# Side work of a scan segment moved to other units of its pipeline, the token transposes two segments ahead

### Which function is being tuned?

```python
def _L0_ffn_ref(x, ...):                    # macaron half: three cycles of a coupling net on x
    ...
    for _ in range(NUM_CYCLES):
        tf = _coupling_net(out, ...)
        coupling = BASE_COUPLING + adaptive_range * (0.7 * gf + 0.3 * tf - 0.5) * 2.0
        out = out + coupling * _twist(out)
    return out
def _L0_attn_ref(resid, norm_w, skip_w, in_w, conv_w, conv_b, wd1, wd2, wd2_b, wB, wC, A_log, W_D, out_w):
    xn = resid * jax.lax.rsqrt(jnp.mean(resid * resid, axis=-1, keepdims=True) + eps) * norm_w
    skip = jnp.einsum('bld,ed->ble', xn, skip_w)
    x = jnp.einsum('bld,ed->ble', xn, in_w)
    ...
    x = jax.nn.silu(xc)                     # xc: causal convolution of x over 4 tokens, plus conv_b
    delta = jax.nn.softplus(jnp.einsum('blr,er->ble', jnp.einsum('ble,re->blr', x, wd1), wd2) + wd2_b)
    Bm = jnp.einsum('ble,ne->bln', x, wB)
    Cm = jnp.einsum('ble,ne->bln', x, wC)
    A = -jnp.exp(A_log)
    def step(h, inp):
        xt, dt, bt, ct = inp
        h = jnp.exp(dt[:, :, None] * A) * h + (dt * xt)[:, :, None] * bt[:, None, :]
        y = jnp.einsum('ben,bn->be', h, ct)
        return (h, y)
    ...
    y = jnp.swapaxes(ys, 0, 1) + W_D * x
    y = y * jax.nn.silu(skip)
    return resid + jnp.einsum('ble,de->bld', y, out_w)
x = L0_attn_resid                            # (4, 1024, 256), float32; inner width 512, 16 states
x = x + 0.5 * _L0_ffn_ref(_layernorm(x), ...)
x = x + _L0_attn_ref(_layernorm(x), ...)
x = x + 0.5 * _L0_ffn_ref(_layernorm(x), ...)
```

### Which lines change?

Within a segment's 32 units, the input projection, convolution, x projection and step sizes of the next segment move to earlier units. The output projection of the segment before moves on TensorE from units 2 and 3 to 6 and 7, its copy on ScalarE from units 4 and 5 to 9 and 10, and its addition on GpSimd from 7 and 8 to 13 and 14. The transposes of tokens, with the normalisation before and the scaled copy after, move to units 23 to 29 and are done for the segment after the next; the loops of ScalarE and TensorE start one segment earlier for that. The gates' units shift by up to three. No operation is added or taken away.

```diff
@@ -594,32 +594,32 @@
     PLACES = {
-        "turn": ((0,), (1,)),
-        "out": ((2, 2), (3, 3)),
-        "in": ((5, 5), (6, 6), (7, 7), (8, 8)),
-        "xproj": ((12, 12),),
-        "skip": ((9, 9), (10, 10), (19, 19), (20, 20)),
-        "dt": ((15,), (16,), (17,), (18,)),
+        "in": ((0, 0), (1, 1), (3, 3), (4, 4)),
+        "out": ((6, 6), (7, 7)),
+        "xproj": ((10, 10),),
+        "skip": ((11, 11), (14, 14), (19, 19), (20, 20)),
+        "dt": ((13,), (15,), (16,), (17,)),
+        "turn": ((24,), (25,)),
     }
     AT = {
-        "xn_tok": (0, 1),
-        "xn": (2, 3),
-        "out_there": (4, 5),
-        "z": (6, 9),
-        "acc": (7, 8, 9, 10),
-        "silu": (11, 11, 11, 11),
-        "proj": (14,),
-        "tanh_s": (12, 12, 21, 22),
-        "step": (17, 18, 19, 20),
-        "softplus": (23,),
-        "conv": (6, 7, 8, 9),
-        "gate": (12, 12, 20, 21),
+        "acc": (2, 3, 5, 6),
+        "silu": (8, 8, 8, 8),
+        "out_there": (9, 10),
+        "proj": (12,),
+        "tanh_s": (13, 16, 21, 22),
+        "step": (15, 17, 18, 19),
+        "softplus": (20,),
+        "xn_tok": (23, 24),
+        "xn": (26, 27),
+        "z": (28, 29),
+        "conv": (2, 3, 5, 6),
+        "gate": (12, 15, 20, 21),
         "finish": (1, 17),
-        "dx": (26, 28),
-        "out_add": (7, 8),
+        "dx": (23, 24),
+        "out_add": (13, 14),
     }
     def due(k, kind):
@@ -630,7 +630,10 @@
         return 0 <= i < SEGS
     def prep(i):
-        return i + 1 < SEGS
+        return 0 <= i + 1 < SEGS
+
+    def turns(i):
+        return 0 <= i + 2 < SEGS
     def puts_out(i):
         return i >= 1
@@ -645,7 +648,7 @@
         return K - pool_before(K)
     def exists(i, kind):
-        return {"out": puts_out(i), "skip": core(i)}.get(kind, prep(i))
+        return {"out": puts_out(i), "skip": core(i), "turn": turns(i)}.get(kind, prep(i))
     def bank_name(i, kind, c, index):
@@ -654,7 +657,7 @@
         return "work", index % 2
     PLAN = []
-    for i in range(-1, SEGS + 1):
+    for i in range(-2, SEGS + 1):
         here = [(at, kind, c, part) for kind in PLACES if exists(i, kind)
                 for c, ats in enumerate(PLACES[kind]) for part, at in enumerate(ats)]
         order = list(PLACES)
@@ -672,7 +675,7 @@
         i, kind, c = use
         p = i + 1
-        return {"turn": ("xn", 2 * p + c + 1), "out": ("out_there", 2 * (i - 1) + c + 1), "in": ("conv", KE * p + c + 1),
+        return {"turn": ("xn", 2 * p + c + 3), "out": ("out_there", 2 * (i - 1) + c + 1), "in": ("conv", KE * p + c + 1),
                 "xproj": ("proj", p + 1), "dt": ("step", KE * p + c + 1), "skip": ("gated", KE * i + c + 1)}[kind]
     with ExitStack() as ctx:
@@ -811,9 +814,8 @@
                                               ACT.Identity, scale=scale[:, at:at + 1], bias=bias[:, at:at + 1])
                 op.then_inc(S[signal], 1)
-            def prepare(i, k):
-                p = i + 1
-                ph = p % 2
+            def turn(i, k):
+                p = i + 2
                 for g in due(k, "xn_tok"):
                     if g == 0 and p == 0:
                         act.wait_ge(S["rstd"], 6)
@@ -822,11 +824,15 @@
                     b = work_there((i, "turn", c))
                     for d in range(KD):
                         o = W128["norm"][0] + d
-                        op = nc.scalar.activation(xn[:, ph, d, c * 2 * P:(c + 1) * 2 * P],
+                        op = nc.scalar.activation(xn[:, p % 2, d, c * 2 * P:(c + 1) * 2 * P],
                                                   b[:, d * 2 * P:(d + 1) * 2 * P], ACT.Copy, scale=w128[:, o:o + 1])
                     op.then_inc(S["xn"], 1)
                 for g in due(k, "z"):
                     standardise(p, g, None, scale_z, shift, "z")
+
+            def prepare(i, k):
+                p = i + 1
+                ph = p % 2
                 for c in due(k, "acc"):
                     b = work_there((i, "in", c))
                     if c == 0 and i > 0:
@@ -869,7 +875,7 @@
                 act.wait_ge(S["gated"], i * KE)
                 nc.scalar.activation(th[:, c, :], b, ACT.Copy).then_inc(S["out_there"], 1)
-            for K in range(-UNITS, TOTAL + UNITS):
+            for K in range(-2 * UNITS, TOTAL + UNITS):
                 i, k = K // UNITS, K % UNITS
                 if 0 <= K - 2 < TOTAL and (K - 2) // UNITS % 2 == 0:
                     keep_carry(K - 2)
@@ -882,6 +888,8 @@
                     prepare(i, k)
                 for c in due(k, "tanh_s") if core(i) else ():
                     gate_half(i, c)
+                if turns(i):
+                    turn(i, k)
         @block.gpsimd
         def _(pool):
@@ -1077,7 +1085,7 @@
                     signal, count = released(former(use))
                     pe.wait_ge(S[signal], count)
                 if kind == "turn":
-                    pe.wait_ge(S["xn_tok"], 2 * p + c + 1)
+                    pe.wait_ge(S["xn_tok"], 2 * (i + 2) + c + 1)
                     for d in range(KD):
                         for t in range(2):
                             op = nc.tensor.transpose(b[:, (2 * d + t) * P:(2 * d + t + 1) * P],
```

### Where does the old version spend its time?

The page is one execution under the profiler, slowest core; times in us unless marked ns, Lnnn a source line. Parts: engine busy times, 40 slices in busy tenths (PEclk is TensorE's granted clock), DMA queues, the critical chain, the costliest instruction groups (busy, mean ns, idle before and its releaser), DMA issues. The chain is left out here.

```text
span 1409.5 us, 10889 instructions
## 1 busy us (share of the span) xinstructions
PE 1152.2 (82%) x2880; PEld 493.8 (35%) x2880; DVE 1151.5 (82%) x1628; ACT 736.5 (52%) x1267; POOL 872.8 (62%) x390
## 2 busy tenths in 40 slices
PE   3999975677779787887879878787987877799997
PEld 2444332223423242342324324232432432444433
DVE  4656584799989979989997988999799899765646
ACT  2554425666464556655555655555566444355442
POOL 0000000989978997997898889789889999000000
PEclk9999987899999999989999999997999989999998
DMA  5000001345424434443443434344344453000001
GB/s 194 0 1 1 0 0 27 141 161 165 153 98 144 173 106 143 146 149 120 138 162 120 151 128 143 117 151 150 119 151 149 150 177 107 0 0 0 31 30 60
DMA packets 46940, 146.47 MB, mean 104 GB/s; under 512 B 4448, under 2 KB 13280, under 8 KB 46880
## 3 DMA queue, kind: packets, MB, share of 16 engines
q1 hardware_dynamic: 46384, 144.96, 30.9%
q10 hardware_dynamic: 496, 0.82, 0.2%
HBM read 141.05 MB, written 4.72 MB: 103 GB/s over the span
## 5 line engine op out<-in xcount | busy, mean ns | idle before, releaser
L897 POOL TENSOR_TENSOR m_u<-m_dx,m_brow 128x1024 f32<-128x1024 f32 x256 | 598.6, 2369 | 22.3 <-DVE m_a_bank L980 22.3
L1126 PE MATMUL m_y_bank<-m_hc,ident 128*128 128x512 f32 x640 | 340.9, 662 | 114.1 <-DVE m_hc L992 113.9
L788 ACT ACTIVATE m_a_bank<-m_delta,m_negA 128x512 f32<-128x512 f32 x512 | 334.4, 683 | 148.1 <-DVE m_hc L992 100.9
L909 POOL TENSOR_TENSOR m_hc_pool<-m_hid,m_crow 128x1024 f32<-128x1024 f32 x96 | 227.0, 2364 | 57.8 <-DVE m_hid L980 57.3
L1126 PEld LDWEIGHTS m_y_bank<-m_hc,ident 128*128 128x128 f32 x640 | 124.1, 206 | 318.5 <-DVE m_hc L992 194.0
L980 DVE TENSOR_TENSOR_SCAN m_a_bank<-m_a_bank,m_carry,m_u 128x512 f32<-128x512 f32 x160 | 196.1, 1271 | 10.9 <-ACT m_a_bank L788 10.9
L992 DVE TENSOR_TENSOR m_hc<-m_a_bank,m_crow 128x512 f32<-128x512 f32 x320 | 202.5, 673 | 0.0
L980 DVE TENSOR_TENSOR_SCAN m_a_bank<-m_a_bank,m_u 128x512 f32<-128x512 f32 x160 | 186.4, 1210 | 11.8 <-ACT m_a_bank L788 10.6
L918 POOL TENSOR_TENSOR m_dx<-m_delta,m_x 128x1024 f32<-128x1024 f32 x16 | 37.7, 2357 | 247.0 <-ACT m_delta L857 247.0
L1126 PE MATMUL m_y_bank<-m_hc_pool,ident 128*128 128x512 f32 x384 | 186.1, 607 | 3.3 <-POOL m_hc_pool L909 3.3
L333 PE MATMUL f_bank<-f_state,w 128*128 128x512 f32 x384 | 181.8, 603 | 0.0
(11 more groups left out here) (111 smaller groups left out, 1117.8 us busy)
## 6 DMA issues: line engine op xcount, KB each, us to landing
m_brow<-bc_rows SPq DMA_DIRECT2D x128, 512.0 KB, 4.9
m_crow<-bc_rows SPq DMA_DIRECT2D x128, 512.0 KB, 4.0
x_tok<-x_in SPq DMA_DIRECT2D x4, 1024.0 KB, 8.5
out<-x_tok SPq DMA_DIRECT2D x3, 1024.0 KB, 4.4
w<-w_in SPq DMA_DIRECT2D x1, 1024.0 KB, 11.9
out<-x_tok SPq DMA_DIRECT2D x2, 512.0 KB, 3.0
w<-w_in SPq DMA_DIRECT2D x1, 750.0 KB, 10.4
w<-w_in ACTq DMA_DIRECT2D x1, 512.0 KB, 5.9
```

What stands on the lines that cost most here:

```text
L788: nc.scalar.activation(a_bank[K % 2][:, j, :], delta[:, i % 2, c, :], ACT.Exp, scale=negA[:, c, n:n + 1]).then_inc(S["a"], 1)
L897: nc.gpsimd.tensor_tensor(u[:, K % U_RING, :, :], dx[:, i % 2, 2 * q:2 * q + 2, :], brow[:, K // 2 % ROW_RING, K % 2, :].unsqueeze(1).to_b ...
L909: nc.gpsimd.tensor_tensor(hc_pool[:, before % POOL_RING, :, :], hid[:, before % POOL_RING, :, :], crow[:, K // 2 % ROW_RING, K % 2, :].uns ...
L1126: op = nc.tensor.matmul(y_bank[:, j, :], ident[:, :], source[:, before % ring, j, :], start=False, stop=K % PASS == PASS - 1)
```

### How long did it take before?

| | |
|---|---|
| time, median of 3 | 1413.06 us (1411.75 to 1414.44) |
| profiled execution: time, span | 1411.41 us, 1409.5 us |
| TensorE busy (share of the span) | 1152.2 us (82%) |
| VectorE busy | 1151.5 us (82%) |
| ScalarE busy | 736.5 us (52%) |
| GpSimd busy | 872.8 us (62%), all of it in the scan |
| mean granted clock of TensorE | 0.937 |

### What did the forecast say?

The prediction took VectorE to bound the scan stage, with GpSimd close behind. It summed 46 - 4 - 8 = 34 us saved, giving 1379 us, with a range of 1364 to 1398 us.

### Did it help?

Change in run time: -2.4%.

The changed kernel takes 1378.14 us (median of 4 runs, 1376.2 to 1379.75), the kernel before 1412.40 us: ratio 0.9756, 95% interval 0.9738 to 0.9774. The prediction was 1379 us. The profiled execution of the changed kernel is the slowest of its four (1379.75 us).

A forecast was written before the change was run, and what follows sets the result against it.

The forecast's parts named there:

- What bounds the stage: Scan stage, 250 to 1190 us: VectorE bounds it, busy 869.2 us, idle about 66 us after its first scan, nearly all behind ScalarE.
- The main term: VectorE's waits at scans and first convolution go: 4.3 us in seven segments and 2.7 us in six, 46 us.
- The reason behind it: ScalarE stands 6.67 us at the output projection's copy, making decays late; the projection's and copy's new units remove this.
- Given back at the start: Second segment's transposes stand on ScalarE between last step sizes and first decays: some 7 us, partly hidden, 4 us counted.
- New waits on GpSimd's inputs: Shortened scan stage: GpSimd busy over 95%, so 8 us allowed for new waits on its inputs.
- The gate: VectorE's waits at the gate, 10.7 us, left as they are, though the first tanh must await GpSimd's output addition.
- the way to the other side: At the first tanh: late output addition stalls ScalarE as long as the copy did, decays slip, 1418 us; slower chance 0.06.

### Why was the prediction right, and which of its terms were not?

**What bounds the stage.** The prediction took VectorE as the bound of the scan stage, with about 66 us of idle time behind ScalarE. That held: VectorE had 63.6 us of waits after its first scan, of which 60.3 named ScalarE (from 250 to 1190 us), and after the change it has 30.8, all of them at the gate.

**The main term, 46 us, held: 49.6 us.** VectorE's waits for decays (31.4 us) and for the convolution's input (18.2 us) went to nothing. The prediction multiplied the 4.3 + 2.7 us of one segment by seven and six segments, which was close.

**The reason behind it was half of the cause.** The prediction blamed ScalarE, which stands 6.67 us at the copy of the output projection with its decays behind it, and credited the projection's and the copy's new places; it gave the input projection's new place no part. With the copy alone one unit later the kernel before took 1410.97 us instead of 1412.81 (its median over the 25 runs made beside these variants): the decays came in time (31.4 to 3.0 us of waits), and the convolution waited instead (18.2 to 46.3 us). The delay comes from TensorE: behind the last gating product it has the feed-through (the products of W_D with x), 3.6 us for each half of the output projection and the sums to do before the input projection, and the convolution needs that. **The main cause of the gain is that the input projection now stands ahead of the output projection, and the copy of the output far enough behind it that ScalarE finds it done: 49.6 us of VectorE's waits go.** With one of the two missing the gain is gone: the later copy alone left 49.3 of the 49.6 us, and the changed kernel with the copies only one unit behind the output projection (units 7 and 8) took 1412.25 us, no faster than before, since in one segment ScalarE stood 5.61 and 4.30 us at them and in six of seven segments one scan waited over 4 us. That the copy needs three units, as the change gives it, is not shown: the kernel before has two, and in the changed kernel's trace both halves of the output projection are done 0.5 us or more before ScalarE reaches the units where copies two units behind would stand. What made two units too few in the kernel before is then that the output projection came right behind the feed-through on TensorE; this is argued from the traces, and no run tested it. Turning the tokens two segments ahead is what makes the order possible and gains nothing alone (1414.27 us against 1412.81).

**Given back at the start, 4 us forecast, 1.1 us found.** From the softplus to the first scan all kernels with the old transposes take 9.0 us, all with the new ones 10.05. The first scan came 3.1 us later in the profiled execution; the other 2.0 us stood ahead of the softplus and are the clock's, below. The moved work takes 6.2 us on ScalarE (250.28 to 256.43), where the prediction counted some 7.

**New waits on GpSimd's inputs, 8 us forecast: this step failed.** GpSimd is busy 94% of the shortened stage, close to the 95% forecast, but VectorE's 3.3 us of waits for its products went to zero. A high busy share alone brought no waits.

**The gate, 10.7 us left as it was: this is the term that was mis-sized most.** It measured 30.8 us. The 22.0 us at the first gates of the segments, where the kernel before had no wait, have two causes. One is the late addition on GpSimd, which the prediction named as the way to the other side; it came true in full in the last segment alone, where ScalarE stood 7.30 us and VectorE 6.37. With the addition two units sooner 10.0 of the 22.0 us went and the time fell by 8.1 us to 1370.02. The other the prediction did not see: ScalarE stands some 4 us at the copy of the x projection, all four of whose products TensorE makes at unit 10, two units ahead of the copy, and the decays and the tanh come behind. With these products divided over units 9 and 10 as well, 2.7 us were left at the first gates and the kernel took 1361.59 us, 8.4 us less again.

That 1379 us was met so closely is luck in part. By the profiled executions, one omission (20 us at the gate) and the clock at the start (2 us) stood against two allowances that were not needed (8 us for GpSimd, 3 of the 4 at the start), a main term 3.6 us too small, 3.3 us of waits on GpSimd that vanished, and 2.5 us less busy time: 22 us against 20.

Open: no run placed the input projection early and the output projection at its old units, or the copies two units behind it in the changed kernel, so what the order on TensorE is worth, apart from the copy's distance, is shown only by the two variants that fail.

### What carries over to other kernels?

In a loop where each engine runs its own order, a wait ahead of a copy names the engine that is late at that place. Before the copy is moved, follow what else waits for the same chain, since the wait can reappear at the next consumer (here, with the copy alone one unit later, 31.4 us at the scans and 18.2 at the convolution became 3.0 and 46.3). Place a piece of side work by both distances: behind the last thing that its producer has to do, and so far ahead of its consumer that the consumer finds it done. Then look again at the next copy with that pattern; here it was the copy of the x projection, and dividing that projection over two units gave 8.4 us by the medians and 5.1 by the profiled spans.

### What did the runs show of the hardware?

The same instructions before the scan took up to 2.0 us longer in some executions. Between 234 and 243 us the granted clock of TensorE was 1.00 (2.4 GHz throughout) in the profiled kernel before, and 0.62 in the changed kernel's, between its two levels of 1.2 and 2.4 GHz; the x projection's eight matmul records took 3.9 us in the one and 6.6 us in the other, and the copy behind it came at 239.99 and at 242.03 us. Five other profiled executions had 0.81 or 1.00 there, four of them with the changed kernel's order of that work, so it isn't the change. TensorE was idle 2.9 us just ahead of that projection in both.

The durations of the large operations hardly changed as both engines filled up: GpSimd's input product took 2367 ns before and 2359 after, VectorE's scan with a carry 1271 and 1270 (between 300 and 1100 us). The Trainium skill, GPSIMD Engine Reference, Key points, says that GpSimd shares its SBUF interfaces with VectorE and that the two contend when a VectorE instruction has two SBUF inputs; the scan and the weighting here read one input from PSUM. These durations agree with it, and so do two pairs of scans of the changed kernel in the segment shown above: 2.45 us while GpSimd stood idle (from 632.32 us) and 2.45 us while it worked (from 641.77 us). No VectorE instruction with two SBUF inputs runs beside GpSimd's work here, so no run shows the contention itself.
